# Loading self attention's projection weights in two column pieces, on one queue in order of use

## The chip, the cores and the metric

The kernel runs on one core of a Trainium2 chip. The metric is the device time of one execution in microseconds (us). A core has TensorE (PE), VectorE (DVE), ScalarE (ACT), GpSimd (POOL) and SyncE (SP), each with an instruction stream of its own; they meet only at semaphores. DMAs are issued here from the streams of SP and ACT.

## What is computed

Eight sequences of x (256 tokens x 160) and of a context (256 x 96) go through a transformer block (self attention, cross attention, a gated feed-forward), and its result through a second, smaller cross attention. The change touches only what feeds self attention:

```python
def cross_attention(x, ctx, wq, wk, wv, wo, bo):
    q = jnp.einsum('bne,ef->bnf', x, wq).reshape(B, N, HEADS, DHEAD).transpose(0, 2, 1, 3)
    k = jnp.einsum('bme,ef->bmf', ctx, wk).reshape(B, M, HEADS, DHEAD).transpose(0, 2, 1, 3)
    v = jnp.einsum('bme,ef->bmf', ctx, wv).reshape(B, M, HEADS, DHEAD).transpose(0, 2, 1, 3)
    scores = jnp.einsum('bhnd,bhmd->bhnm', q, k) * SCALE
    attn = jax.nn.softmax(scores, axis=-1)
    out = jnp.einsum('bhnm,bhmd->bhnd', attn, v)
    out = out.transpose(0, 2, 1, 3).reshape(B, N, HEADS * DHEAD)
    return jnp.einsum('bnf,fe->bne', out, wo) + bo

x = cross_attention(layer_norm(x, g1, be1), layer_norm(x, g1, be1), wq1, wk1, wv1, wo1, bo1) + x
x = cross_attention(layer_norm(x, g2, be2), context, wq2, wk2, wv2, wo2, bo2) + x
return geglu_ff(layer_norm(x, g3, be3), w_ff1, b_ff1, w_ff2, b_ff2) + x
```

There are 20 heads of 64, so wq1, wk1 and wv1 are 160 x 1280, all fp32.

## The kernel before

**Split weights.** A projection is computed as a sum of products of rounded (fp32r) high parts and low parts (`split_product`): w_hi x_hi + w_lo x_hi + w_hi x_lo, and one product for the 32 rows of the 160 that do not fit in 128 partitions (w_st x_st, 96 rows: high, low, high). So each weight is staged as it is loaded, and then split: w_hi is a rounded copy of the 128 main rows, w_lo is staging minus w_hi (on VectorE, two SBUF operands), w_st is a rounded copy of the 96 stacked rows, and 32 of those rows get a low part (on VectorE). Each of these runs over all 1280 columns for Wq, Wk, Wv of self attention. In the opening, ACT makes w_hi (`split_high`, line 507), POOL makes w_st (line 472), and VectorE makes the low parts (`split_low`, lines 651 and 656). Staging lies in buffers that are used later: val_buf, prob, pT and f_h (lines 302 to 304).

**Order of DMAs.** ACT's queue carries the three weights, then w_ctx (both context weights) and wo (output weights of both attentions). SP's queue carries x of the first batch, col, row, ctx and the small ones, and then x of the next two batches. col holds the vectors for the affine of the layer norm, row the bias rows, for whose arrival POOL waits before its first normalisation.

**The opening.** VectorE normalises x (xn), TensorE transposes it (ln0T), VectorE applies the affine (xaff), ACT and VectorE make x_hi, x_lo and x_st. TensorE waits until both Wq and Wk are split in full (line 1187), and then fills the banks pa and pb with qk0 and qk1.

**Slots.** The rest is a list of slots, written by hand as tables (`FIRST`, `SECOND`, ...). A slot of self attention handles a pair of heads. Its words name the fill of bank pa, the fill of bank pb, and extra steps, each with the batch's offset. "qk4" projects columns 512 to 639 to queries and keys of heads 8 and 9; "v2" projects columns 512 to 767 to the values of heads 8 to 11; "ctx" transposes the context; "wctx0" and "wctx1" split the first and second context weight (1280 columns each). In a slot TensorE does: the scores of the pair (s_bank), values times probabilities of the pair two slots back (o_bank), the fills, the transposes of the pair one slot back (t_bank), the output projection (y_bank). VectorE does: the row maxima nmax, the copy oT, rinv, and what the fills need (qk_lo, the copy to val_buf). ACT does: the copies pT of the pair two slots back, then the exps (prob), then qk_hi. POOL normalises prob (line 438). TensorE's scores of a slot wait for the exps of the slot before; o_bank waits for pT.

The first ten slots are those of `FIRST`; slot 0 starts at 28.4 us, slot 1 at 32.6, slot 2 at 37.0, slot 3 at 43.0, slot 4 at 48.6, slot 5 at 54.0, slot 6 at 58.7 and slot 7 at 65.2 us of the profile.

Of the kernel before, what the change touches and what calls it, by code (L numbers as in the profile page):

```python
# [200 lines left out]
def build(nc, x, ctx, w_main, w_rem, w_ctx, w_o, w_f2, wq_p, wk_p, wv_p, wqca_p, wkca_p, wvca_p,  # L201
          wout_p, cols, rows, expand, mask_k, mask_v, out):
    es = ExitStack()
    with es:
# [133 lines left out]
        MAIN = {W_Q1: 1, W_K1: 2, W_V1: 3, W_CTX: 4, W_Q2: 6, W_F1: 8}  # L338
        REST = {W_Q1: 1, W_K1: 2, W_V1: 3, W_Q2: 4, W_F1: 6}
        DONE = {W_Q1: 2, W_K1: 4, W_V1: 6, W_CTX: 8, W_Q2: 12, W_F1: 16}  # L340
# [929 lines left out]
```

## Time and profile before

| what | us |
|---|---|
| median of 3 runs (1187.91 to 1194.83) | 1188.65 |
| the profiled execution | 1184.23 |
| its span | 1182.3 |

One execution was profiled. The span runs from its first to its last instruction, and the execution's own time is 1.9 us longer. Durations and starts below are all from this execution; its time is 4.4 us under the median of the three runs. Sums are made against 1184.23.

How to read the rows: a row of the timeline gives the start, the duration (of one instruction or, with xN, of N merged ones), the engine, the source line, the operation, what it writes <- what it reads, the shapes, and in brackets the idle time of the engine just before it and what ended it. PEld is the loading of weights into TensorE, PE the matmuls. Matmuls overlap, so starts matter more than durations there. PEclk is the granted clock of TensorE as a share of the full one. A DMA's "us to landing" runs from its issue to its landing.

### The profile page before, as it was taken

The numbers are of one execution on the slowest core, as the hardware profiler recorded it, in microseconds if no ns is written. First come the engines' busy times: TensorE is split into PE (matmuls) and PEld (weight loads), VectorE is DVE, ScalarE is ACT, GpSimd is POOL, SyncE is SP. The second block draws the span as 40 slices with busy tenths as digits, with TensorE's granted clock in tenths as the row PEclk, the third lists the DMA queues.
The fourth block names the chain that finished last, engine by engine and source line by source line (L and its number), as shares of the span: only waits on it lengthen the run. The fifth ranks groups of instructions, "written<-read, shape, count | busy, mean of one in ns | idle before, by whom it ended". The sixth has DMA issues, their size and how long they took to land.

```text
span 1182.3 us, 26064 instructions
## 1 busy us (share of the span) xinstructions
PE 1083.2 (92%) x9264; PEld 876.9 (74%) x9264; DVE 762.5 (64%) x1888; ACT 811.9 (69%) x2584; POOL 518.9 (44%) x563
## 2 busy tenths in 40 slices
PE   2988999999989999899999999899998999999876
PEld 1877877888768787786778877687777878877554
DVE  7787667766765666757766576765666566565543
ACT  2777776776576676766668677776678658677644
POOL 4444444545343444444445354444445435344423
PEclk9999999999999999999999999999899999999988
DMA  9010000000000000000000000000000000000000
GB/s 283 2 62 21 2 1 5 1 2 7 5 1 12 2 1 6 1 13 1 1 5 2 13 1 2 5 7 7 1 5 2 7 2 1 1 7 2 1 6 6
DMA packets 12773, 15.15 MB, mean 13 GB/s; under 512 B 3140, under 2 KB 11080, under 8 KB 12648
## 3 DMA queue, kind: packets, MB, share of 16 engines
q10 hardware_dynamic: 4064, 8.36, 2.2%
q1 hardware_dynamic: 8584, 5.13, 1.6%
q8 instruction: 77, 1.26, 0.4%
q14 instruction: 48, 0.39, 0.1%
HBM read 12.18 MB, written 1.31 MB: 11 GB/s over the span
## 4 chain that ended last, share of the span: by engine, by line
PE 65%; ACT 15%; DVE 13%; issue 6%; DMA 0%; POOL 0%; POOLq 0%; ACTq 0%; DVEq 0%
PE o_bank L1033 12%; PE s_bank L990 11%; PE t_bank L1005 10%; PE pa L943 8%; ACT prob L528 8%; PE y_bank L1051 6%; PE pb L943 5%; DVE nmax L689 4%; ACT pT L541 3%; PE pa L951 3%; PE pb L1117 2%; PE pb L951 2%; DVE qk_lo L760 2%; ACT qk_hi L553 2%; DVE x_st L754 1%
## 5 line engine op out<-in xcount | busy, mean ns | idle before, releaser
L438 POOL TENSOR_TENSOR prob<-prob,rinv 128x512 f32<-128x512 f32 (+2 forms) x448 | 430.8, 982 | 620.5 <-DVE rinv L697 620.4
L528 ACT ACTIVATE prob<-s_bank,nmax 128x256 f32<-128x256 f32 (+2 forms) x832 | 384.3, 473 | 283.0 <-DVE nmax L689 244.6
L689 DVE TENSOR_REDUCE nmax<-s_bank 128x2 f32<-128x512 f32 (+1 forms) x384 | 246.5, 684 | 115.4 <-PE s_bank L990 113.7
L541 ACT ACTIVATE pT<-t_bank 128x512 f32<-128x512 f32 (+1 forms) x448 | 228.7, 573 | 29.8 <-PE t_bank L1005 29.4
L1005 PE MATMUL t_bank<-ident,prob 128*128 128x128 f32 (+2 forms) x1664 | 221.6, 275 | 1.0 <-ACT pT L541 0.8
L1033 PE MATMUL o_bank<-pT,val_buf 128*64 128x256 f32 x1280 | 173.8, 392 | 25.8 <-ACT pT L541 25.4
L1005 PEld LDWEIGHTS t_bank<-ident,prob 128*128 128x128 f32 (+2 forms) x1664 | 190.6, 143 | 8.8 <-issue 3.9
L528 ACT ACTIVATION_READ_ACCUMULATOR prob<-s_bank,nmax 128x1 f32 (+1 forms) x832 | 169.0, 203 | 0.0
L697 DVE RECIPROCAL rinv<-rsum 128x2 f32<-128x2 f32 (+1 forms) x448 | 71.6, 162 | 143.4 <-ACT prob L528 141.2
L760 DVE TENSOR_TENSOR qk_lo<-pa,qk_hi 128x512 fp32r<-128x512 f32 x155 | 107.1, 691 | 56.9 <-ACT qk_hi L553 56.9
L1033 PEld LDWEIGHTS o_bank<-pT,val_buf 128*64 128x64 f32 x1280 | 77.6, 136 | 78.5 <-ACT pT L541 40.1
L990 PE MATMUL s_bank<-qk_hi 64*128 64x256 f32 x640 | 107.1, 331 | 13.0 <-ACT prob L528 12.7
L1051 PE MATMUL y_bank<-wo,oT 128*128 128x160 f32 x640 | 114.2, 301 | 0.0
L553 ACT ACTIVATE qk_hi<-pa 128x512 fp32r<-128x512 f32 x155 | 94.1, 607 | 16.1 <-PE pa L943 14.0
L943 PE MATMUL pa<-x_hi,w_hi 128*128 128x256 f32 x238 | 80.2, 337 | 17.4 <-DVE w_st L656 12.8
L1051 PEld LDWEIGHTS y_bank<-wo,oT 128*128 128x128 f32 x640 | 92.2, 191 | 0.0
L990 PEld LDWEIGHTS s_bank<-qk_hi 64*128 64x128 f32 x640 | 60.3, 185 | 41.3 <-issue 21.4
L990 PE MATMUL s_bank<-qk_hi,qk_lo 64*128 64x256 f32 x640 | 90.4, 278 | 0.0
L990 PE MATMUL s_bank<-qk_lo,qk_hi 64*128 64x256 f32 x640 | 90.0, 277 | 0.0
L943 PEld LDWEIGHTS pa<-x_hi,w_hi 128*128 128x128 f32 x238 | 45.1, 189 | 59.9 <-issue 41.6
L706 DVE COPY oT<-o_bank 128x256 f32<-128x256 f32 x160 | 66.7, 417 | 7.5 <-PE o_bank L1033 7.1
L943 PE MATMUL pa<-x_st,w_st 96*128 96x256 f32 x238 | 67.9, 285 | 0.0
(227 smaller groups left out, 1899.8 us busy)
## 6 DMA issues: line engine op xcount, KB each, us to landing
wo<-in_w_o ACTq DMA_DIRECT2D x1, 1600.0 KB, 24.1
xs<-in_x SPq DMA_DIRECT2D x8, 160.0 KB, 2.3
second_buf<-in_w_main ACTq DMA_DIRECT2D x2, 640.0 KB, 4.4
out<-o_sb SPq DMA_DIRECT2D x8, 160.0 KB, 1.9
second_buf<-in_w_ctx ACTq DMA_DIRECT2D x1, 960.0 KB, 16.2
second_buf<-in_w_rem ACTq DMA_DIRECT2D x2, 480.0 KB, 5.5
ctx_in<-in_ctx SPq DMA_DIRECT2D x8, 96.0 KB, 2.0
val_buf<-in_w_main ACTq DMA_DIRECT2D x1, 640.0 KB, 4.3
```

Source lines behind the costliest of these rows:

```text
L438: pool.tensor_tensor(p, p, r, ALU.mult).then_inc(sems["norm_ready"], 1)
L528: last = act.activation(prob[0:min(q, P), i % RING, t * k:t * k + k], s_bank[i % 2][0:min(q, P), t * TOK:t * TOK + k], ACT.Exp, bias=nmax[ ...
L541: act.activation(pT[:, i % RINGT, :, 0:q], src, ACT.Copy).then_inc(sems["pT_ready"], 1)
L553: act.activation(qk_place(qk_hi, name), qk_source(name, b), ACT.Copy).then_inc(sems["qk_hi_ready"], 1)
L689: dve.tensor_reduce(nmax[:, i % RINGT, :], s_bank[i % 2][:, :].rearrange("p (t k) -> p t k", t=2)[:, :, 0:k], AX.X, ALU.max, negate=True). ...
L697: dve.reciprocal(rinv[0:q, i % RINGT, 0:t], rsum[0:q, i % RINGT, 0:t]).then_inc(sems["recip_ready"], 1)
L760: dve.tensor_tensor(qk_place(qk_lo, name), qk_source(name, b), qk_place(qk_hi, name).bitcast(F32), ALU.subtract)\
L943: last = pe.matmul(out_ap, l, r, start=(n == 0), stop=(n == 3))
L990: last[u] = pe.matmul(s_bank[u][0:CTX if kind == "ca" else P, t * TOK:t * TOK + k], q, ks, start=(n == 0), stop=(n == parts - 1))
L1005: last = pe.transpose(tb[0:kk, c * q + t * P:c * q + t * P + qq], prob[0:qq, i % RING, t * k + c * P:t * k + c * P + kk], ident[0:qq, 0:qq])
L1033: last = pe.matmul(o_bank[rows_, 0:q], v, pT[0:kk, i % RINGT, c, 0:q], start=(c == 0), stop=(c == 1), skip_group_check=True)
L1051: last = pe.matmul(y_bank[:, t * DIM:(t + 1) * DIM], oT[:, (n * PAIRS + pair) % 2, t * P:(t + 1) * P], wo[:, a * PAIRS + pair, :], start=( ...
```

## The change

Wq, Wk and Wv of self attention are loaded in two pieces of columns, 0 to 511 and 512 to 1279, each piece as a main part (128 rows) and a stacked part (96 rows). All pieces go on SP's queue behind x: the three first pieces, then the three second ones. Behind them stand the first half of wo, ctx, row, w_ctx, the second half of wo, and the small ones. ACT's queue keeps col alone. Wk's staging moves from prob to f_g and f_w.

w_st is now split on ACT, next to w_hi, and no longer on POOL. TensorE waits for the first pieces of Wq and Wk before qk0, for their second pieces before qk4, for the first piece of Wv before v0 and for its second before v2. The second pieces are split late: Wq's on ACT ahead of the take of qk0, and on VectorE between the takes of qk0 and qk1 and in slot 0; Wk's ahead of and in slots 0 and 1; Wv's in slots 1 to 3. In the table v2, v3 and v4 go from slots 2, 3, 4 to 4, 5, 7, ctx from slot 5 to 2, wctx0 from slot 2 to 3. ACT's copies pT of units 0, 2 and 4 wait in addition until the staging under them has been read.

```diff
-    ("self", 0, ["qk2+0 v0+0", "qk3+0 v1+0 res0+0", "qk4+0 v2+0 wctx0+0", "qk5+0 v3+0", "qk6+0 v4+0 stats0+1 wctx1+0",
-                 "qk7+0 ctx+0 var0+1 lq2+0", "qk8+0 qk9+0 rows0+1", "- ln0T+1 res0+1 wq20+0", "qk0+1 v0+1", "qk1+1 v1+1 wq21+0"]),
+    ("self", 0, ["qk2+0 v0+0 wk1+0", "qk3+0 v1+0 res0+0 wk1r+0 wv1+0", "qk4+0 ctx+0 wv1r+0", "qk5+0 - wctx0+0 wv1m+0", "qk6+0 v2+0 stats0+1 wctx1+0",
+                 "qk7+0 v3+0 var0+1 lq2+0", "qk8+0 qk9+0 rows0+1", "v4+0 ln0T+1 res0+1 wq20+0", "qk0+1 v0+1", "qk1+1 v1+1 wq21+0"]),
...
+        PIECE = (slice(0, 4 * P), slice(4 * P, INNER))
...
+        PIECES = [(W_Q1, 0), (W_K1, 0), (W_V1, 0), (W_Q1, 1), (W_K1, 1), (W_V1, 1)]
...
             load_x(0)
-            with nc.allow_non_contiguous_dma(reason="vectors and padded heads"):
-                sp.dma_start(col[:], cols).then_inc(cols_loaded, 16)
+            with nc.allow_non_contiguous_dma(reason="vectors, pieces of weights and padded heads"):
+                for i, c in PIECES:
+                    load_piece(i, c)
+                load_wo(0)
+                load_ctx(0)
                 sp.dma_start(row[:], rows.to_broadcast([P, 4, DIM])).then_inc(rows_loaded, 16)
-                load_ctx(0)
+                sp.dma_start(stage_ctx.rearrange("p (a n) -> p a n", a=2), w_ctx.rearrange("a p n -> p a n"))\
+                  .then_inc(w_loaded[W_CTX], 16)
+                load_wo(1)
                 load_ca(0)
...
-            for i in (W_Q1, W_K1, W_V1):
-                pool.wait_ge(w_loaded[i], 32)
-                pool.tensor_scalar(w_st[:, i, :], stage[i][1], DH ** -0.5 if i == W_Q1 else 1.0, None, ALU.mult)\
-                    .then_inc(w_st_ready, 1)
             pool.wait_ge(rows_loaded, 16)
...
-            for i in (W_Q1, W_K1, W_V1):
-                split_high(i)
-                if i == W_Q1:
-                    high_halves(0, 0)
+            split_high(W_Q1, 0)
+            split_high(W_K1, 0)
+            high_halves(0, 0)
+            split_high(W_V1, 0)
+            split_high(W_Q1, 1)
             take_high("qk0", 0)
             take_high("qk1", 0)
+            split_high(W_K1, 1)
...
             fill("pb", "ln0T", 0)
-            pe.wait_ge(w_lo_ready, DONE[W_K1])
             fill("pa", "qk0", 0)
             fill("pb", "qk1", 0)
```

How the instructions stand. VectorE, from x_lo of the opening to the first rinv, before:

```order
L750 TENSOR_TENSOR x_lo<-xaff,x_hi 128x256
L754 TENSOR_TENSOR x_st<-xaff,x_st 32x256
L651 SCALAR_TENSOR_TENSOR w_lo<-val_buf,w_hi 128x1280
L656 SCALAR_TENSOR_TENSOR w_st<-val_buf,w_st 32x1280
L651 SCALAR_TENSOR_TENSOR w_lo<-prob,w_hi 128x1280
L656 SCALAR_TENSOR_TENSOR w_st<-f_h,w_st 32x1280
L651 SCALAR_TENSOR_TENSOR w_lo<-pT,w_hi 128x1280
L656 SCALAR_TENSOR_TENSOR w_st<-pT,w_st 32x1280
L760 TENSOR_TENSOR qk_lo<-pa,qk_hi 128x512
L760 TENSOR_TENSOR qk_lo<-pb,qk_hi 128x512
L689 TENSOR_REDUCE nmax<-s_bank 128x2 x2
L697 RECIPROCAL rinv<-rsum 128x2 x2
```

VectorE, from the last xn instruction to the same take of qk0, now:

```order
L671 SCALAR_TENSOR_TENSOR w_lo<-val_buf,w_hi 128x512
L766 TENSOR_SCALAR xaff<-pb,col 128x256
L768 TENSOR_SCALAR xaff<-pb,col 96x256
L680 SCALAR_TENSOR_TENSOR w_st<-val_buf,w_st 32x512
L671 SCALAR_TENSOR_TENSOR w_lo<-f_g,w_hi 128x512
L680 SCALAR_TENSOR_TENSOR w_st<-f_h,w_st 32x512
L774 TENSOR_TENSOR x_lo<-xaff,x_hi 128x256
L778 TENSOR_TENSOR x_st<-xaff,x_st 32x256
L671 SCALAR_TENSOR_TENSOR w_lo<-pT,w_hi 128x512
L680 SCALAR_TENSOR_TENSOR w_st<-pT,w_st 32x512
L784 TENSOR_TENSOR qk_lo<-pa,qk_hi 128x512
```

Four full-width splits stood between x_lo and the moment at which TensorE could start; now three of 512 columns stand ahead of x_lo, and one more ahead of xaff.

VectorE in slot 0 and at the start of slot 1, now (before, nmax, rinv, qk_lo and the copy to val_buf followed each other without the splits of 768 columns):

```order
L713 TENSOR_REDUCE nmax<-s_bank 128x2 x2
L680 SCALAR_TENSOR_TENSOR w_st<-val_buf,w_st 32x768
L721 RECIPROCAL rinv<-rsum 128x2 x2
L784 TENSOR_TENSOR qk_lo<-pa,qk_hi 128x512
L886 COPY val_buf<-pb 128x2x256
L671 SCALAR_TENSOR_TENSOR w_lo<-f_w,w_hi 128x768
L713 TENSOR_REDUCE nmax<-s_bank 128x2 x2
L680 SCALAR_TENSOR_TENSOR w_st<-f_h,w_st 32x768
```

w_st of Wq's second piece now stands ahead of slot 0's rinv, w_lo of Wk's between the copy of v0 and slot 1's nmax, and w_st of Wk's ahead of slot 1's rinv.

ACT, from slot 0's exps to slot 2's, before:

```order
L528 ACTIVATE prob,rsum<-s_bank,nmax 128x256 x4
L553 ACTIVATE qk_hi<-pa 128x512
L528 ACTIVATE prob,rsum<-s_bank,nmax 128x256 x4
L553 ACTIVATE qk_hi<-pa 128x512
L541 ACTIVATE pT<-t_bank 128x512 x2
L528 ACTIVATE prob,rsum<-s_bank,nmax 128x256 x4
```

ACT, the same stretch now:

```order
L543 ACTIVATE prob,rsum<-s_bank,nmax 128x256 x4
L569 ACTIVATE qk_hi<-pa 128x512
L543 ACTIVATE prob,rsum<-s_bank,nmax 128x256 x4
L569 ACTIVATE qk_hi<-pa 128x512
L521 ACTIVATE w_hi<-pT 128x768
L522 ACTIVATE w_st<-pT 96x768
L557 ACTIVATE pT<-t_bank 128x512 x2
```

The two splits of Wv's second piece now stand between the exps of slot 1 and the pT copies that slot 2's o_bank waits for.

## Rows read from the trace of the kernel before

**Rows 1.** The page's part 1: busy time, share of the span, instructions of each engine

```profile
PE 1083.2 (92%) x9264; PEld 876.9 (74%) x9264; DVE 762.5 (64%) x1888; ACT 811.9 (69%) x2584; POOL 518.9 (44%) x563
```

**Rows 2.** Windows: stretch, length, busy PE, PEld, DVE, ACT, POOL, PEclk, DMA share, GB/s

```profile
0.00:20.00 20.00, 1.35 (x4) 0.53 (x4) 12.62 (x16) 5.82 (x6) 12.57 (x12) 1.00 0.93 274
20.00:40.00 20.00, 13.85 (x104) 12.06 (x105) 15.85 (x22) 7.62 (x25) 5.58 (x6) 1.00 0.48 145
40.00:60.00 20.00, 19.70 (x177) 16.74 (x175) 14.39 (x31) 15.35 (x46) 8.15 (x8) 1.00 0.06 15
```

**Rows 3.** Timeline of the opening: start, us, engine, line, instruction, [idle before <-releaser]

```profile
5.41 0.55 DVE L715 BATCH_NORM_STATS2 stats<-xs 128x6 f32<-128x160 f32 x2 [5.41 <-DMA xs<-in_x]
...
7.35 0.35 DVE L731 TENSOR_SCALAR xn<-xs,mv_ln,rstd 128x128 f32<-128x128 f32 x1 [0.90 <-POOL rstd L443]
...
7.63 3.45 POOL L472 TENSOR_SCALAR w_st<-val_buf 96x1280 fp32r<-96x1280 f32 x1 [0.39 <-DMA val_buf<-in_w_rem]
7.89 3.27 DVE L731 TENSOR_SCALAR xn<-xs,mv_ln,rstd 128x128 f32<-128x128 f32 x1
...
12.02 0.54 DVE L742 TENSOR_SCALAR xaff<-pb,col 128x256 f32<-128x256 f32 x1 [0.86 <-PE pb L1101]
...
13.05 2.36 DVE L750 TENSOR_TENSOR x_lo<-xaff,x_hi 128x256 fp32r<-128x256 f32 x1
...
17.41 4.16 DVE L656 SCALAR_TENSOR_TENSOR w_st<-val_buf,w_st 32x1280 fp32r<-32x1280 f32 x1
...
23.12 1.48 DVE L656 SCALAR_TENSOR_TENSOR w_st<-f_h,w_st 32x1280 fp32r<-32x1280 f32 x1
...
24.66 0.58 PE L943 MATMUL pa<-x_hi,w_hi 128*128 128x256 f32 x1 [12.75 <-DVE w_st L656]
```

**Rows 4.** The page's part 6, DMA issues: KB each, median us to landing

```profile
xs<-in_x SPq DMA_DIRECT2D x8, 160.0 KB, 2.3
second_buf<-in_w_main ACTq DMA_DIRECT2D x2, 640.0 KB, 4.4
...
second_buf<-in_w_rem ACTq DMA_DIRECT2D x2, 480.0 KB, 5.5
```

**Rows 5.** Timeline, 80 to 84 us: half a weight split with POOL idle

```profile
82.49 0.82 DVE L670 SCALAR_TENSOR_TENSOR w_lo<-second_buf,w_hi 128x640 fp32r<-128x640 f32 x1
```

**Rows 6.** Timeline, 68 to 76 us: a slot that splits half a weight

```profile
69.18 1.07 DVE L750 TENSOR_TENSOR x_lo<-xaff,x_hi 128x256 fp32r<-128x256 f32 x1
...
69.34 0.73 ACT L517 ACTIVATE w_hi<-second_buf 128x640 fp32r<-128x640 f32 x1
...
69.97 0.73 ACT L518 ACTIVATE w_st<-second_buf 96x640 fp32r<-96x640 f32 x1
...
71.72 1.08 PE L1033 MATMUL o_bank<-pT,val_buf 128*64 128x256 f32 x8 [1.65 <-ACT pT L541]
```

**Rows 7.** Timeline: POOL's first normalisation, of slot 0

```profile
32.03 2.04 POOL L438 TENSOR_TENSOR prob<-prob,rinv 128x512 f32<-128x512 f32 x2 [11.35 <-DVE rinv L697]
```

**Rows 8.** Timeline, 33 to 39 us: slots 0 and 1, start of slot 2

```profile
33.72 0.68 DVE L862 COPY val_buf<-pb 128x512 f32<-128x512 f32 x1
...
34.32 1.28 DVE L689 TENSOR_REDUCE nmax<-s_bank 128x2 f32<-128x512 f32 x2
...
35.87 1.04 PE L1005 MATMUL t_bank<-ident,prob 128*128 128x128 f32 x8
...
37.33 1.10 ACT L541 ACTIVATE pT<-t_bank 128x512 f32<-128x512 f32 x2
...
38.49 1.08 PE L1033 MATMUL o_bank<-pT,val_buf 128*64 128x256 f32 x8 [0.49 <-ACT pT L541]
```

**Rows 9.** Chain of waits, 24 to 60 us: start, us, what (a value fill)

```profile
46.25 0.96 PE pb L943 x8
```

**Rows 10.** Timeline, 56 to 62 us: the context fill and a wait for pT

```profile
57.00 0.38 PE L1105 MATMUL pb<-ident,ctx_in 128*96 128x128 f32 x2
...
60.64 1.08 PE L1033 MATMUL o_bank<-pT,val_buf 128*64 128x256 f32 x8 [0.93 <-ACT pT L541]
```

More of the change, by code:

```diff
@@ L325, in build @@
         w_loaded = [es.enter_context(nc.semaphore(f"w_loaded{i}")) for i in range(NW + 1)]
+        piece_loaded = {(i, c): es.enter_context(nc.semaphore(f"piece_loaded{i}{c}"))
+                        for i in (W_Q1, W_K1, W_V1) for c in range(2)}
         cols_loaded, rows_loaded = sem("cols_loaded"), sem("rows_loaded")
-        wo_loaded, small_loaded = sem("wo_loaded"), sem("small_loaded")
+        wo_loaded = [es.enter_context(nc.semaphore(f"wo_loaded{a}")) for a in range(2)]
+        small_loaded = sem("small_loaded")
         w_hi_ready, w_st_ready, w_lo_ready = sem("w_hi_ready"), sem("w_st_ready"), sem("w_lo_ready")
@@ L337, in build @@
         W_CTX = NW
[L338 to L340 removed]
+        PIECES = [(W_Q1, 0), (W_K1, 0), (W_V1, 0), (W_Q1, 1), (W_K1, 1), (W_V1, 1)]
+        MAIN = {W_CTX: 7, W_Q2: 9, W_F1: 11}
+        REST = {W_Q2: 7, W_F1: 9}
+        DONE = {W_CTX: 14, W_Q2: 18, W_F1: 22}
         HALF = INNER // 2
@@ L494, in load_w, with split_high @@
                 act.dma_start(stage[i][1], w_rem[i]).then_inc(w_loaded[i], 16)
-            for i in (W_Q1, W_K1, W_V1):
-                load_w(i)
-            act.dma_start(stage_ctx.rearrange("p (a n) -> p a n", a=2), w_ctx.rearrange("a p n -> p a n"))\
-               .then_inc(w_loaded[W_CTX], 16)
-            act.dma_start(wo[:], w_o.rearrange("a (j p) e -> p (a j) e", p=P)).then_inc(wo_loaded, 16)
-            def split_high(i):
-                act.wait_ge(w_loaded[i], 32)
+            with nc.allow_non_contiguous_dma(reason="vectors"):
+                act.dma_start(col[:], cols).then_inc(cols_loaded, 16)
+            def split_high(i, c):
+                act.wait_ge(piece_loaded[i, c], 32)
+                main, rem = stage1[i]
                 sc = DH ** -0.5 if i == W_Q1 else 1.0
-                act.activation(w_hi[:, i, :], stage[i][0], ACT.Copy, scale=sc).then_inc(w_hi_ready, 1)
+                act.activation(w_hi[:, i, PIECE[c]], main[c], ACT.Copy, scale=sc).then_inc(w_hi_ready, 1)
+                act.activation(w_st[:, i, PIECE[c]], rem[:, PIECE[c]], ACT.Copy, scale=sc).then_inc(w_st_ready, 1)
             def split_high_ctx(half):
@@ L625, in _ @@
                     act.activation(s2[:], s2[:], ACT.Exp).then_inc(sems["s2_exp"], 1)
+                if slot.due("wv1") is not None:
+                    split_high(W_V1, 1)
                 for half in range(2):
@@ L896, in _ @@
                     take_o(ends_group(i - 2))
+                if slot.due("wk1") is not None:
+                    split_low_rows(W_Q1, 1)
+                if slot.due("wk1r") is not None:
+                    split_low_rows(W_K1, 1)
+                if slot.due("wv1r") is not None:
+                    split_low_rows(W_V1, 1)
+                if slot.due("wv1m") is not None:
+                    split_low(W_V1, 1)
                 for n in ff_after(i, 1):
@@ L922, in _ @@
                         ln_sums(k, slot.due(f"sum{k}"))
+                if slot.due("wk1") is not None:
+                    split_low(W_K1, 1)
                 for half in range(2):
@@ L1044, in project @@
                 n = Y_ORDER.index((kind, b))
-                if (kind, b, pair) == ("self", 0, 0):
-                    pe.wait_ge(wo_loaded, 16)
+                if b == 0 and pair == 0:
+                    pe.wait_ge(wo_loaded[a], 16)
                 pe.wait_ge(sems["o_ready"], g + 1)
@@ L1061, in fill @@
                     c = slice(int(name[2]) * P, (int(name[2]) + 1) * P)
+                    if (name, b) in (("qk0", 0), ("qk4", 0)):
+                        pe.wait_ge(w_lo_ready, 2 * PIECES.index((W_K1, int(name == "qk4"))) + 2)
                     pe.wait_ge(sems["lo_ready0"], 2 * b + 2)
```

51 lines of the change are left out of this document (33 added, 18 removed).

## The prediction

> **What bounds the kernel now.** I read the page's busy shares first: TensorE is busy 92% of the span, the other engines 44 to 74% [rows 1]. So over most of the run nothing but TensorE's own work sets the time, and this change takes none of that work away. The windows then show where TensorE is not busy: 1.35 of the first 20 us and 13.85 of the next 20, but 19.70 of the third 20 us [rows 2]. Some 24 us are open at the start, and only there can this change win.
>
> The timeline of the opening says what fills them [rows 3]. VectorE waits 5.41 us for x. It normalises from 7.35, but its third instruction, 0.35 us long when it is first issued, takes 3.27, ending when POOL's w_st split (7.63, 3.45 us) has ended. x_lo takes 2.36 and the first w_st 4.16, where the same instruction at 23.12 takes 1.48. So while POOL splits, VectorE stands: about 2.9 + 1.9 + 2.7 = 7.5 us. Then TensorE's first projection at 24.66 waits for all 1280 columns of Wq and Wk, the last of which is VectorE's w_st from 23.12.
>
> **The change, part by part: the opening.** x's DMA is now ahead of everything on SP's queue, and ACT's queue has only the small col. An x load by itself lands 2.3 us after issue [rows 4], so from 0.74 (its issue now) x is there at 3.0; with the weights right behind I take 3.3. The bounds are 3.0 and today's 5.4.
>
> From x to the first xn: 7.35 - 5.41 = 1.9, so 5.2. Four xn instructions without POOL beside them: 1.2 (today from 7.35 to about 11.1, less the 2.9), so 6.4. TensorE's transposes to the first xaff: today about 0.9 (to 12.02), so 7.3; the first piece of w_lo lies inside this. xaff to x_lo is 13.05 - 12.02 = 1.0, so 8.3. Price of a VectorE split: 0.82 for 640 columns [rows 5], 1.48 for 1280 [rows 3], that is 1.04 ns a column, so 0.68 for 512 and 0.95 for 768. After xaff stand three splits of 512 columns (w_st of Wq, w_lo and w_st of Wk), 2.0, so 10.3, and x_lo and x_st of 256 columns, 0.42 each by the same line, so 11.2. **TensorE starts at 11.2 in place of 24.66: 13.4 us earlier.** With x at 3.0 or at 5.4 it is 13.7 or 11.3.
>
> Is the data there? The DMA engines move 274 GB/s in the first 20 us [rows 2]. On a single queue by itself 640 KB land after 4.4 us and 480 KB, issued about 0.45 later, after 5.5 [rows 4]: these 480 KB need about 1.5 us behind the others, over 300 GB/s, so one queue is not slower than two. At 274, a first piece (448 KB) takes 1.7 and a second (672 KB) 2.5: first pieces at 4.7, 6.4 and 8.1, second at 10.6, 13.1 and 15.6, then half of wo, ctx, and row at about 20.2. ACT's splits: 0.73 for 640 columns [rows 6], so about 0.6 for 512 and 0.84 for 768. ACT has Wk's first piece split by 7.6, VectorE wants it from 9.0. All this hides under VectorE.
>
> One wait remains. POOL waits for row before its first normalisation. Today that one starts at 32.03, 7.4 after TensorE's start, and takes 2.04 [rows 7]; the transposes that use it start at 35.87, 11.2 after TensorE's start [rows 8]. From 11.2 these become 18.6 and 22.4. row at 20.2 + 2.04 = 22.2: just hidden. At 250 GB/s row comes at 22, and 1.8 us would show. I take nothing, and 1 us for the range.
>
> **The slots.** The second pieces go from the idle opening into slots where TensorE is busy nearly all the time, and what doesn't fit is given back.
> - Slot 0: w_lo of Wk's second piece, 0.95 on VectorE, stands between v0's copy (33.72 + 0.68 today) and the next nmax, which today starts at 34.32, as soon as the copy is done [rows 8]. All of it shows. It also reads two SBUF operands while POOL normalises, as x_lo does in the later slot: 1.07 in place of 0.42 [rows 6]. I take 1.0, up to 2.
> - Slot 1: ACT splits Wv's second piece (2 x 0.84) ahead of pT. TensorE already waits 0.49 there for pT [rows 8]. The nearest row is a later slot in which ACT splits 640 columns twice ahead of pT, and TensorE waits 1.65 [rows 6]. I take 1.7.
> - Slots 3 and 4: both wctx splits now stand in adjacent slots, the first beside Wv's w_lo. Slot 3 has one fill, so TensorE comes to slot 4 about 1 us sooner (a value fill is 0.96 [rows 9]), but VectorE doesn't: it has nmax 1.28 [rows 8], w_lo 0.95, wc_lo of 1280 columns 1.48 [rows 3], and oT, rinv and qk_lo, by the price a column about 1.4, in all 5.1 us. 1.0 shows, and about 0.5 more at slot 4's wc_lo, with pT behind it.
> - Value fills and the context fill are moved, not added. Slot 2 becomes 0.65 shorter (0.96 less about 0.3 for the context fill), slot 3 0.96, slot 5 0.65 longer, slot 7 0.96. Sum nothing; slot 7's v4 stands ahead of ln0T and so ahead of the affine that ACT and pT wait for, so no stall hides it.
> - Back comes the wait of 0.93 for pT after the context fill [rows 10], since ACT's two copies of it are now in a slot that has a wait anyway.
>
> Wq's second w_lo (0.95) stands between the takes of qk0 and qk1, where VectorE waits for ACT, and shows 0.1. The other VectorE splits (w_st of the three second pieces, ahead of rinv) delay rinv by about 0.45 each; POOL's result has over 1 us until the transposes, so I cost them at nothing. Without that cover they would cost 1.4.
>
> Given back: 1.0 + 1.7 + 1.5 - 0.9 = 3.3 us. Net 13.4 - 3.3 = **10.1 us**. After slot 7 nothing differs, and a lead once won stays. The profiled execution took 1184.23 us (span 1182.3); it becomes 1174.1. The median of the runs is 1188.65, 4.4 higher, so I forecast 1178.5 in its terms.
>
> The Trainium skill (SBUF — State Buffer, "Who interferes with whom") says that VectorE shares a pair of ports with GpSimd, as an exclusive lock for a whole instruction, where it reads two SBUF operands or runs a tensor_scalar in its two-port mode. The rows of 3.27, 2.36 and 4.16 agree. It speaks for the opening and against the slots: by it w_lo in slot 0 would wait out the rest of a normalisation (half of 2.04) and then take its full 0.95, so the give back would be up to 1.0 larger than my sum.
>
> **Rivals.**
> - *Slots hide more than I think.* For: VectorE and ACT are busy only 14.39 and 15.35 of the third 20 us [rows 2], and a light slot 2 follows. Against: the 1.65 [rows 6]. Giving back under 1.5 makes it 1174 to 1177 in the median's terms. Chance 0.2.
> - *Slots give back more, or x is no earlier.* Every moved split exposed, VectorE 5 x 0.95 + ACT 1.7, gives back 6.4; x at 5.4 takes 2.1. The result is 1181.5 to 1185. Chance 0.25.
> - *Slower: the one queue.* If the pieces on one queue don't overlap, row is late, and POOL's first normalisation with it. 4.85 MB stand up to and with row: at 274 GB/s it lands at 20.2, at 160 at 33, at 120 at 43. Normalising starts today at 32.03, with 35.87 - 34.07 = 1.8 us of slack to the transposes [rows 7, 8]; with 3.3 given back the kernel is slower once row lands after 32.0 + 1.8 - 3.3 = 30.5, which is 4.85 MB / 28.1 us = 173 GB/s or less. At 120 GB/s the loss is 43 - 30.5 = 12.5, so 1201. Against: the over 300 GB/s of a queue by itself [rows 4]. Chance 0.04.
> - *Pieces split no work at all*, TensorE still waiting for whole weights: no, qk0 to qk3 and v0, v1 lie in the first 512 columns. Then POOL's removal alone would win 7.5, 1181. Chance 0.01.
>
> The Trainium skill (DMA: Bandwidth & Descriptors, Measured) advises transfers of 1 MiB and more, with about 2 us fixed for each. If the fixed part were paid one after another, twelve pieces would make the third rival true. No row here shows such a thing.
>
> **How the numbers follow.** The case of the sum, 1177 to 1181, has 0.5. The range 1172.5 to 1184 takes in the first two rivals but their ends, the row wait of 1, and the port's 1. A change of 1% is 11.9 us, about what a measurement of this kernel can tell from no change. Faster by over 1% is below 1176.8: the first rival with its better half and part of the sum's lower edge, 0.27. Slower by over 1%: half of the third rival's, 0.03. Within: 0.70.
>
> **What would show it.** TensorE's first projection at 11.2 (10.6 to 13.3); no xn instruction over 0.4; row landing before 20.3; w_lo of Wk in slot 0 pushing nmax by about 1; TensorE waiting some 2 us for pT in slot 2. Slot 8 then starts about 10 us earlier than today, and the rest is a shifted copy. The forecast is wrong if row lands after 22, or if slots 0 to 7 give back under 1.5 or over 6.

## The result, and the profile after

| | before | after |
|---|---|---|
| median of 15 runs each, us | 1188.65 (1181.71 to 1197.19) | 1181.73 (1175.53 to 1190.21) |
| profiled execution (its span), us | 1184.23 (1182.3) | 1179.02 (1177.0) |
| mean granted clock of TensorE there | 0.984 | 0.974 |

The ratio after to before, over all runs, is 0.9927, 95% interval 0.9903 to 0.995: of 1188.65 that is 8.7 us less, with 5.9 to 11.5 in the interval. The two medians themselves lie 6.9 apart. The forecast was 1178.5 (10.1 less), range 1172.5 to 1184. The change is faster, by less than the 1% that was named as the bound.

Below is the page's part 1 of after, TensorE's row, and then its windows; [rows 1] and [rows 2] are their counterparts.

```profile
PE 1094.2 (93%) x9264; PEld 885.5 (75%) x9264; DVE 756.0 (64%) x1894; ACT 814.9 (69%) x2593; POOL 508.6 (43%) x560
```

```profile
0.00:20.00 20.00, 9.25 (x52) 8.01 (x54) 12.81 (x28) 11.82 (x24) 1.91 (x9) 1.00 0.94 249
20.00:40.00 20.00, 16.46 (x134) 12.90 (x132) 15.13 (x27) 13.42 (x39) 9.00 (x9) 0.91 0.68 176
40.00:60.00 20.00, 19.59 (x172) 16.61 (x169) 15.49 (x39) 14.11 (x44) 6.83 (x7) 1.00 0.18 59
```

TensorE does 7.9 us more in the first 20 us. It has the same 9264 matmuls and yet 11.0 us more busy time. The clock can account for that: one minus the granted clock, summed over the time, is 31.2 us in after and 19.4 in before, and the second window already shows 0.91 where it was 1.00. POOL has lost its weight splits: 1.91 us busy in place of 12.57.

The opening of after, from the timeline (counterpart of [rows 3]):

```profile
3.30 0.55 DVE L739 BATCH_NORM_STATS2 stats<-xs 128x6 f32<-128x160 f32 x2 [3.30 <-DMA xs<-in_x]
...
5.24 0.35 DVE L755 TENSOR_SCALAR xn<-xs,mv_ln,rstd 128x128 f32<-128x128 f32 x1 [0.90 <-POOL rstd L464]
5.50 0.37 DVE L756 TENSOR_SCALAR xn<-xs,mv_ln,rstd 128x96 f32<-128x96 f32 x1
...
6.16 0.63 ACT L521 ACTIVATE w_hi<-val_buf 128x512 fp32r<-128x512 f32 x1 [3.66 <-DMA val_buf<-in_w_rem]
...
6.82 0.69 DVE L671 SCALAR_TENSOR_TENSOR w_lo<-val_buf,w_hi 128x512 fp32r<-128x512 f32 x1 [0.41 <-ACT w_hi L521]
7.43 0.54 DVE L766 TENSOR_SCALAR xaff<-pb,col 128x256 f32<-128x256 f32 x1
...
8.17 4.74 SPq L397 DMA_DIRECT2D ctx_in<-in_ctx  x1
...
10.60 0.43 DVE L774 TENSOR_TENSOR x_lo<-xaff,x_hi 128x256 fp32r<-128x256 f32 x1
...
11.62 0.55 PE L981 MATMUL pa<-x_hi,w_hi 128*128 128x256 f32 x1 [4.46 <-DVE x_st L778]
...
12.95 0.64 SPq L408 DMA_DIRECT2D row<-in_rows  x1
```

The chain is the forecast one: x at 3.30, four short xn instructions, one piece of Wq under the transposes, xaff at 7.43, three splits of 512 columns, x_lo and x_st, TensorE at 11.62. Two things differ: w_lo waited 0.41 for ACT, whose piece had landed late (6.1); and SP's queue stood 4.74 us at the issue of ctx, so row was issued only at 12.95.

Where the lead (start in before less start in after) is lost is read from when TensorE starts the scores of each slot:

```
           first proj.  slot 0     1      2      3      4      5      6      7      8
before        24.66     28.42  32.64  37.02  43.03  48.56  54.02  58.73  65.18  69.09
after         11.62     15.30  19.70  24.94  33.21  37.71  44.06  50.00  55.45  60.37
lead          13.04     13.12  12.94  12.08   9.82  10.85   9.96   8.73   9.73   8.72
```

From slot 8 to about 400 us the lead stays 8.7 to 8.9. After that it moves only in stretches where one kernel or the other has half the clock, and ends at 4.9 in the last slots (5.2 in the whole time). So the change has given 8.7 us by 70 us, and of these 3.5 went later, in stretches of half clock. The stretch in which most is lost, slots 1 and 2, from the timeline of after:

```profile
21.37 0.95 DVE L671 SCALAR_TENSOR_TENSOR w_lo<-f_w,w_hi 128x768 fp32r<-128x768 f32 x1
...
23.55 1.48 DVE L680 SCALAR_TENSOR_TENSOR w_st<-f_h,w_st 32x768 fp32r<-32x768 f32 x1
```

```profile
22.16 2.06 POOL L459 TENSOR_TENSOR prob<-prob,rinv 128x512 f32<-128x512 f32 x2 [17.03 <-DMA row<-in_rows]
```

```profile
25.24 0.87 ACT L521 ACTIVATE w_hi<-pT 128x768 fp32r<-128x768 f32 x1
25.98 0.84 ACT L522 ACTIVATE w_st<-pT 96x768 fp32r<-96x768 f32 x1
```

```profile
23.27 0.66 PE L1043 MATMUL t_bank<-ident,prob 128*128 128x128 f32 x4 [0.19 <-POOL prob L459]
24.27 0.66 PE L1043 MATMUL t_bank<-ident,prob 128*128 128x128 f32 x4 [0.34 <-POOL prob L459]
...
27.84 1.89 PE L1071 MATMUL o_bank<-pT,val_buf 128*64 128x256 f32 x8 [1.92 <-ACT pT L557]
29.66 0.58 PE L981 MATMUL pa<-x_hi,w_hi 128*128 128x256 f32 x1
```

And its windows there:

```profile
26.00:28.00 2.00, 0.16 (x2) 0.16 (x4) 1.90 (x4) 2.00 (x5) 2.00 (x3) 0.99 1.15 375
28.00:30.00 2.00, 2.00 (x9) 0.88 (x8) 0.22 (x1) 1.60 (x8) 0.16 (x1) 0.50 1.09 256
30.00:32.00 2.00, 2.00 (x13) 2.00 (x13) 1.38 (x4) 0.32 (x1) 0.54 (x1) 0.65 0.83 205
```

Three costs stand here. POOL's first normalisation waited for row, and the transposes (t_bank) for POOL. o_bank waited 1.92 us for pT, behind ACT's two splits of Wv. Of these 0.49 were there before [rows 8], so the wait grew by 1.43, where the forecast gave back 1.7. Then the granted clock was 0.50, its level of 1.2 GHz, and the eight values matmuls took 1.89 us where the same group took 1.08 in [rows 8]. The last was in no term of the sum.

### The profile page after: what moved, and what is told of

Same layout as the page of the kernel before. It is cut to its first block, busy times and chain, and to the rows that moved or that the text cites. A ratio compares the mean times of both kernels' runs of the same rounds, so it can differ in the third digit from the quotient of the medians.

```text
span 1177.0 us, 26086 instructions
## 1 busy us (share of the span) xinstructions
PE 1094.2 (93%) x9264; PEld 885.5 (75%) x9264; DVE 756.0 (64%) x1894; ACT 814.9 (69%) x2593; POOL 508.6 (43%) x560
## 4 chain that ended last, share of the span: by engine, by line
PE 68%; ACT 14%; DVE 12%; issue 5%; DMA 0%; POOL 0%; POOLq 0%; SPq 0%; ACTq 0%; DVEq 0%
PE o_bank L1071 13%; PE s_bank L1028 11%; PE t_bank L1043 11%; PE pa L981 9%; ACT prob L543 8%; PE y_bank L1089 6%; PE pb L981 5%; DVE nmax L713 4%; PE pa L989 3%; ACT pT L557 3%; PE pb L1157 2%; PE pb L989 2%; ACT qk_hi L569 1%; PE pa L1169 1%; DVE qk_lo L784 1%
## 5 line engine op out<-in xcount | busy, mean ns | idle before, releaser
L557 ACT ACTIVATE pT<-t_bank 128x512 f32<-128x512 f32 (+1 forms) x448 | 228.8, 572 | 30.3 <-PE t_bank L1043 29.6
L1028 PE MATMUL s_bank<-qk_hi 64*128 64x256 f32 x640 | 107.6, 332 | 11.5 <-ACT prob L543 11.4
```

What stands on the lines that cost most here:

```text
L557: act.activation(pT[:, i % RINGT, :, 0:q], src, ACT.Copy).then_inc(sems["pT_ready"], 1)
L1028: last[u] = pe.matmul(s_bank[u][0:CTX if kind == "ca" else P, t * TOK:t * TOK + k], q, ks, start=(n == 0), stop=(n == parts - 1))
```

## The experiments

The question was what makes slots 1 and 2 dear, and what in the opening won the 13 us. Times of a single profile differ by several us with the clock, so the first eight are read by slot starts, in one profile each.

Slot starts are not free of TensorE's pace either. In every kernel its first projections start 0.21 us apart and the later ones 0.12, though PEclk reads 1.00 in those windows. In after the pace changes near 17.7 us:

```profile
17.25 0.41 PE L981 MATMUL pa<-x_hi,w_lo 128*128 128x256 f32 x1
17.47 0.41 PE L981 MATMUL pa<-x_lo,w_hi 128*128 128x256 f32 x1
...
17.95 0.28 PE L981 MATMUL pa<-x_hi,w_lo 128*128 128x256 f32 x1
18.07 0.28 PE L981 MATMUL pa<-x_lo,w_hi 128*128 128x256 f32 x1
```

That is 6.1 us behind TensorE's first projection. It is 4.9 in before and between 3.1 and 9.5 in the others, and slot 0 takes 4.0 to 5.3 us accordingly. So a difference of about 1 us at a single slot start is not yet an effect of an edit. Slots 3 to 7 take 27.16 to 27.20 us in the ten profiles of kernels that load in pieces, save the last with its fills first, against 26.06 in before.

**The same kernel again.** No edit.

> The changed kernel once more. Theory (the half-clock stretch in slot 2 follows from TensorE's 1.9 us wait for pT): slot 2 starts near 24.9, TensorE waits about 1.9 for pT, the granted clock falls to about 0.5 within 1 us behind that wait, slot 3 starts at 33.2 and slot 8 near 60.4. Rival (the clock fell by chance at that place, as it does elsewhere in the run): the wait is there, the clock stays at 1.00, slot 3 starts near 31.6 and slot 8 near 58.8.

TensorE 11.55, slot 2 at 27.05, slot 3 at 32.84, slot 8 at 60.00. POOL's row and TensorE's two transposes, from the timeline:

```profile
23.21 3.75 POOL L459 TENSOR_TENSOR prob<-prob,rinv 128x512 f32<-128x512 f32 x3 [17.99 <-DMA row<-in_rows]
```

```profile
24.31 0.66 PE L1043 MATMUL t_bank<-ident,prob 128*128 128x128 f32 x4 [1.34 <-POOL prob L459]
26.02 1.10 PE L1043 MATMUL t_bank<-ident,prob 128*128 128x128 f32 x4 [1.05 <-POOL prob L459]
```

row came 1.05 us later than in the first profile. The transposes then waited 1.34 and 1.05 and the wait for pT, which both theories had expected, had gone; the clock was 0.52 from 26 to 28 us and 0.63 from 28 to 30. Two causes thus stand in one place: whichever is later shows. A third stands beside row. VectorE's w_st of Wk's second piece met POOL's first normalisation, and each held the other up. w_st, 0.95 by itself, took 1.64:

```profile
23.43 1.64 DVE L680 SCALAR_TENSOR_TENSOR w_st<-f_h,w_st 32x768 fp32r<-32x768 f32 x1
```

POOL's three instructions in the row above took 3.75; two take 2.04 [rows 7], so three by themselves would take 3.1. The one held up is the second, from 24.21, with 1.75 instead of 1.04. The second transposes waited for it, so 0.7 of their 1.05 is VectorE's split.

**row issued early.** Ahead of Wv's second piece, wo and ctx.

```diff
                     load_piece(i, c)
+                    if (i, c) == (W_K1, 1):
+                        sp.dma_start(row[:], rows.to_broadcast([P, 4, DIM])).then_inc(rows_loaded, 16)
                 load_wo(0)
                 load_ctx(0)
-                sp.dma_start(row[:], rows.to_broadcast([P, 4, DIM])).then_inc(rows_loaded, 16)
```

> row's DMA goes from behind ctx to right behind Wk's second piece. Rival theory (the lateness of row, 22.1, is what slots 1 and 2 pay for): POOL's first normalisation starts at 19.5 in place of 22.16, slot 2 starts about 0.9 earlier, near 24.0, and the wait for pT in slot 2 falls under 1 us. Main theory (ACT's splits of Wv ahead of pT are the cause): slot 2 starts 0.5 to 0.9 earlier but the wait for pT stays at 1.5 us or more, and slot 8 is within 0.9 of 60.4, near 59.6.

TensorE's wait in slot 2 and the windows behind it:

```profile
28.39 1.98 PE L1072 MATMUL o_bank<-pT,val_buf 128*64 128x256 f32 x8 [1.93 <-ACT pT L558]
```

```profile
28.00:30.00 2.00, 1.61 (x8) 0.77 (x8) 0.44 (x1) 2.00 (x9) 0.18 (x1) 0.50 0.95 306
30.00:32.00 2.00, 2.00 (x10) 1.71 (x8) 1.53 (x4) 0.15 (x2) 0.00 (x0) 0.50 0.82 221
32.00:34.00 2.00, 2.00 (x11) 1.99 (x11) 1.03 (x5) 1.45 (x4) 1.91 (x2) 0.50 0.41 112
```

POOL no longer waited for row (it began at 20.02, released by VectorE), and slot 1 took 4.49 us in place of 5.24. But o_bank waited 1.93, as the theory of ACT's splits had it, and half clock lasted from 28 to 34. Slot 3 began at 35.09, slot 8 at 62.26 (expected 59.6): later than unedited. What made it later is the pace and not row: the slow matmuls of the opening lasted until 20.9 us here (17.7 in after), so slot 1 began at 21.00 (19.70), and slot 2, with half clock for twice as long, took 9.60 (8.27). Why the pace was slower for longer is open.

**Wv's split in slot 0.** ACT's two splits move from slot 1 to slot 0.

```diff
-    ("self", 0, ["qk2+0 v0+0 wk1+0", "qk3+0 v1+0 res0+0 wk1r+0 wv1+0", "qk4+0 ctx+0 wv1r+0", "qk5+0 - wctx0+0 wv1m+0", "qk6+0 v2+0 stats0+1 wctx1+0",
+    ("self", 0, ["qk2+0 v0+0 wk1+0 wv1+0", "qk3+0 v1+0 res0+0 wk1r+0", "qk4+0 ctx+0 wv1r+0", "qk5+0 - wctx0+0 wv1m+0", "qk6+0 v2+0 stats0+1 wctx1+0",
```

> ACT splits Wv's second piece in slot 0, where it has a gap of 2.7 us before slot 1's exps, in place of slot 1, ahead of pT. Main theory: the wait for pT in slot 2 falls from 1.92 to under 0.5, the clock stays at 1.00, slot 3 starts 2.5 to 3.5 earlier (near 30.2) and slot 8 near 57.5. Rival (row's lateness): slot 2 unchanged, the wait stays over 1.5, slot 8 near 60.4.

No wait for pT was left, but row landed at 23.1 again, the transposes waited 0.99 and 1.05, and the clock was 0.50 from 28 to 30. Slot 3 at 32.84, slot 8 at 60.01, as in the unchanged repeat, where about 30.2 and 57.5 had been expected.

**TensorE kept busy in the wait.** Fourteen matmuls into the free bank pa ahead of the values of slot 2; they write only what the next fill overwrites.

```diff
+                if i == 2:
+                    wait_pos(pe, "pa_taken", number("qk3", 0))
+                    for _ in range(14):
+                        pe.matmul(fill_bank["pa"][:, 0:TOK], w_hi[:, W_Q1, 0:P], x_hi[:, 0, :], start=True, stop=True)
                 if ended is not None:
                     values(ended)
```

> 14 extra matmuls of Wq's first 128 columns into bank pa stand between slot 2's scores and its wait for pT; the bank is overwritten by the next fill, so the output is the same. They fill about 1.7 of the 1.9 us wait. Main theory (idle TensorE costs the clock): the clock stays at 1.00, values and fills run at full speed, slot 3 starts 1.5 to 2 earlier than 33.2 although the wait for pT ends at the same time, slot 8 near 58.7. Rival (the clock falls by chance or for another reason): slot 3 at 33.2 or later.

Timeline and windows:

```profile
25.82 1.90 PE L1237 MATMUL pa<-x_hi,w_hi 128*128 128x256 f32 x14
27.66 1.08 PE L1071 MATMUL o_bank<-pT,val_buf 128*64 128x256 f32 x8
```

```profile
26.00:28.00 2.00, 2.00 (x18) 1.80 (x20) 1.56 (x3) 2.00 (x6) 2.00 (x3) 1.00 1.14 374
28.00:30.00 2.00, 2.00 (x19) 1.54 (x16) 1.18 (x2) 1.27 (x7) 0.07 (x1) 1.00 0.97 262
```

row landed at 22.0, as in the first profile of after. The values started at 27.66 in place of 27.84, so pT was hardly earlier, but the clock stayed at 1.00, the eight matmuls took 1.08 instead of 1.89, and slot 3 began at 31.46 instead of 33.21, slot 8 at 58.63 (expected 58.7). Of the 1.75 us at slot 3, 0.18 is the earlier start of slot 2. That prices the half clock behind the wait: 1.57 us.

**Both: row early and Wv in slot 0.** The two edits above together.

> Both edits together: row right behind Wk's second piece, and Wv's second piece split on ACT in slot 0. So far either wait of TensorE, the one for row through the transposes or the one for pT, was enough for the clock to fall. Theory (two waits, each of which covers the other): no wait over 0.6 us in slots 1 and 2, the clock stays at 1.00 from 22 to 34, slot 2 starts near 24.0, slot 3 near 29.6 and slot 8 near 56.8. Rival (the clock falls in this stretch whatever TensorE does, or a third wait stands behind): slot 3 at 31 or later, slot 8 at 58.4 or later.

TensorE in slot 2, and a window from slot 0 to slot 8:

```profile
24.46 0.39 PE L1029 MATMUL s_bank<-qk_hi 64*128 64x256 f32 x2 [1.11 <-ACT prob L544]
...
25.92 1.08 PE L1072 MATMUL o_bank<-pT,val_buf 128*64 128x256 f32 x8 [0.48 <-ACT pT L558]
```

```profile
16.00:60.00 44.00, 38.54 (x342) 32.22 (x342) 36.61 (x76) 33.62 (x98) 19.03 (x19) 1.00 0.46 129
```

Slot 2 at 24.46, slot 3 at 29.72, slot 8 at 56.92, where 24.0, 29.6 and 56.8 had been expected. Neither edit alone brought slot 8 forward (62.26 and 60.01); together they won 3.45 over the first profile, 3.1 and 2.6 over its two repeats (60.00 above, 59.51 below), and the lead is 12.17. Two waits that cover each other have to go together. A third wait was left against the expectation of none over 0.6: 1.11 for the exps of slot 1, which come late because w_lo of Wk's second piece stands ahead of their nmax. Slot 1 took 5.37, 1.0 more than before, as the forecast had it. This run's whole time was 1185.83 all the same, at a mean clock of 0.963.

**Before, with w_st on ACT.** Only POOL's part of the change: the kernel before, its DMAs as they were.

```diff
-            for i in (W_Q1, W_K1, W_V1):
-                pool.wait_ge(w_loaded[i], 32)
-                pool.tensor_scalar(w_st[:, i, :], stage[i][1], DH ** -0.5 if i == W_Q1 else 1.0, None, ALU.mult)\
-                    .then_inc(w_st_ready, 1)
...
                 act.activation(w_hi[:, i, :], stage[i][0], ACT.Copy, scale=sc).then_inc(w_hi_ready, 1)
+                act.activation(w_st[:, i, :], stage[i][1], ACT.Copy, scale=sc).then_inc(w_st_ready, 1)
```

> The kernel before, with its three w_st splits (whole weights) on ACT in place of POOL and nothing else changed. Theory (VectorE stood for 7.5 us behind POOL's splits): xn, x_lo and w_st on VectorE take 0.35, 0.43 and 1.49; TensorE's first projection starts at 17 to 17.7 in place of 24.66, and slot 8 near 62. Rival (those waits hid behind the arrival of the weights): ACT becomes the chain, TensorE starts at 21 or later.

VectorE's instructions and TensorE's start, from the timeline:

```profile
8.09 0.34 DVE L728 TENSOR_SCALAR xn<-xs,mv_ln,rstd 128x128 f32<-128x128 f32 x1
...
10.59 0.42 DVE L747 TENSOR_TENSOR x_lo<-xaff,x_hi 128x256 fp32r<-128x256 f32 x1
...
13.02 1.48 DVE L653 SCALAR_TENSOR_TENSOR w_st<-val_buf,w_st 32x1280 fp32r<-32x1280 f32 x1
```

```profile
17.59 0.58 PE L940 MATMUL pa<-x_hi,w_hi 128*128 128x256 f32 x1 [8.13 <-DVE w_st L653]
```

0.34, 0.42 and 1.48 in place of 3.27, 2.36 and 4.16 [rows 3]: VectorE stood only because POOL was splitting. TensorE starts 7.07 us earlier, of the 7.5 that the forecast counted, and slot 8 6.07 (6.75 in the timed profile below, whose slow pace ended 3.1 us behind TensorE's start instead of 8.9). The Trainium skill (SBUF — State Buffer, "Who interferes with whom") calls the port pair of the two engines an exclusive lock that blocks the later one fully; by that rule the three had to fall back to their own lengths, and they did.

**After, with the first pieces' w_st on POOL.** The same edit from the other side: POOL splits w_st of the first pieces, ACT only that of the second.

```diff
+            for i in (W_Q1, W_K1, W_V1):
+                pool.wait_ge(piece_loaded[i, 0], 32)
+                pool.tensor_scalar(w_st[:, i, PIECE[0]], stage1[i][1][:, PIECE[0]], DH ** -0.5 if i == W_Q1 else 1.0, None, ALU.mult)\
+                    .then_inc(w_st_pool, 1)
...
-                act.activation(w_st[:, i, PIECE[c]], rem[:, PIECE[c]], ACT.Copy, scale=sc).then_inc(w_st_ready, 1)
+                if c == 1:
+                    act.activation(w_st[:, i, PIECE[c]], rem[:, PIECE[c]], ACT.Copy, scale=sc).then_inc(w_st_ready, 1)
```

> The changed kernel with w_st of the three first pieces (512 columns each) back on POOL. Theory (the pieces bring most, POOL's splits cost VectorE only what they overlap): POOL takes about 1.4 each, VectorE waits for it in two of its splits, TensorE starts 0.7 to 2 later than 11.5, at 12.2 to 13.5. Rival (taking the splits from POOL is what brings the opening its time): TensorE starts after 15.

TensorE at 12.56, 0.94 later. With x early and short pieces POOL's splits (1.51, 1.82 and 1.48 us) begin at 6.05, when three of the four xn have begun, and cost VectorE little: w_lo 0.87 (0.69), w_st 1.08 (0.68). So what moving w_st off POOL is worth depends on the rest: 7.1 us alone, 0.9 when the pieces are there. The two parts of the change overlap.

**The stacked parts on ACT's queue.**

```diff
-                sp.dma_start(rem[:, PIECE[c]], w_rem[i][:, PIECE[c]]).then_inc(piece_loaded[i, c], 16)
...
                 act.dma_start(col[:], cols).then_inc(cols_loaded, 16)
+                for i, c in PIECES:
+                    act.dma_start(stage1[i][1][:, PIECE[c]], w_rem[i][:, PIECE[c]]).then_inc(piece_loaded[i, c], 16)
```

> The stacked part of each piece goes from SP's queue to ACT's, the main part stays; the order of use is kept on both. If one queue moves as much as two: first pieces land at about 6.1, 7.5 and 9.4 as before, row within 1 us of 22.1 or 23.2, TensorE starts at 11.5. If the single queue holds the data back: first pieces land 1 us earlier, row before 20.5, and slot 2 starts near 24. Against it: ACT issues 7 DMAs of 0.45 us ahead of its table load, so its first split cannot start before about 5.2, still ahead of the data.

```profile
11.62 0.55 PE L982 MATMUL pa<-x_hi,w_hi 128*128 128x256 f32 x1 [4.39 <-DVE x_st L779]
```

```profile
19.94 2.04 POOL L458 TENSOR_TENSOR prob<-prob,rinv 128x512 f32<-128x512 f32 x2 [14.74 <-DMA row<-in_rows]
```

TensorE starts at 11.62 either way, so the single queue cost the opening nothing. But the data came earlier. The last stacked piece of weights was there at 15.5; on one queue, in six profiles with the same order, at 17.5 to 18.5. In the first 10 us 239 GB/s were moved, on one queue 210 to 229 in ten profiles. By what was expected before the run, row at 19.9 (2.2 to 3.3 earlier) says that the single queue does hold the later data back. It won nothing: POOL's normalisation, no longer late, now stood beside w_lo of Wk's second piece, which took 1.76 in place of 0.95, and slot 2 began at 25.41 (against 24.94 and 27.05) behind a wait of 1.79 for the exps:

```profile
25.41 0.39 PE L1029 MATMUL s_bank<-qk_hi 64*128 64x256 f32 x2 [1.79 <-ACT prob L544]
```

Then o_bank waited 1.93 for pT, and the clock was 0.50 from about 26 to 33.

The Trainium skill (DMA: Bandwidth & Descriptors, "Issuing engines are not separate DMA queues") says that a second issuing engine saves only the time of the issue. TensorE's start agrees. So does the last piece, issued 2.5 us earlier and landed 2.1 earlier. row landed 2.2 earlier, though its issue ended only 1.2 earlier (12.4 instead of 13.6). One profile cannot tell the earlier issue from a faster pair of queues.

**Timed.** After again; both edits; and the kernel before with w_st on ACT, in five rounds beside 25 runs of before (median 1189.94).

> The changed kernel, timed. So far its 15 runs follow the mean granted clock closely: 1177.6 us at 0.977, 1190.2 at 0.959. Theory (the lead won by slot 8, 8.8 us, stays, and what differs from run to run is how much half clock falls into it): 6 to 10 us under the kernel before in the median, and slot 8 at 60.0 to 60.4. Rival (the kernel gives back part of the lead later because it runs at half clock more often): median gain under 6.

> row early and Wv split in slot 0, timed. Its single look had slot 8 at 56.92, 12.2 ahead of the kernel before, and yet 1185.8 us at a mean clock of 0.963. Theory: the median is 9 to 14 us under the kernel before and 2 to 5 under the changed kernel. Rival (a lead in the opening is given back as half clock later): no less than the changed kernel.

> The kernel before with only w_st moved from POOL to ACT, timed. Its single look had slot 8 at 63.02, 6.1 ahead, without any half clock in the opening. Theory: 5 to 7 us under the kernel before. Rival (clock losses): under 3.

```
                              median us (runs)   ratio to before, 95%       slot 8   mean clock
after                         1181.60 (11)       0.9920 (0.9892 to 0.9949)  59.51    0.9705
row early, Wv in slot 0       1178.64 (9)        0.9908 (0.9872 to 0.9943)  56.89    0.9701
before, w_st on ACT           1181.85 (12)       0.9938 (0.9910 to 0.9967)  62.34    0.9737
```

All three beat before; among themselves the intervals overlap. Against before, the three medians are 8.3, 11.3 and 8.1 us lower, where 6 to 10, 9 to 14 and 5 to 7 had been expected. The 2.6 us that the two edits win at slot 8 is within what the runs differ by. Most of the result is to be had by one move, ACT in place of POOL: 6.1 to 6.8 us of lead at slot 8, where after has 8.7 to 9.6.

What the runs differ by goes with the clock. Over the runs of each kernel the time goes with the mean granted clock (correlation 0.93 or more in size), by 7 to 9 us for 0.01. By those lines, at the same clock of 0.972, before takes 1190.9 and after 1180.2: 10.7 less. That agrees with the 8.7 to 9.6 of slot 8 and the 1.6 lost to half clock in slot 2. With both edits it is 12.3 less (12.2 at slot 8), with w_st on ACT alone 7.0 (6.1 to 6.8). The mean clock of after was lower than that of before (0.9705 against 0.9731 over the 25 runs), worth some 2 us, but that difference is not clear of the spread of the runs.

**Fills ahead of values as well.** Both edits, and in slots 2, 4 and 8 the fills stand before the values.

```diff
-                if ended is not None:
+                if ended is not None and i not in (2, 4, 8):
                     values(ended)
                 for bank_name, name, b in slot.fills:
                     fill(bank_name, name, b)
+                if ended is not None and i in (2, 4, 8):
+                    values(ended)
```

> row early, Wv in slot 0, and in slots 2, 4 and 8 TensorE runs the fills ahead of the values that wait for pT (0.48, 0.67 and 1.44 us). Theory: slots 2 and 4 give their waits back, slot 8 starts at 55.7 to 56.0 in place of 56.92; slot 8 itself is bound by VectorE's split and the exps behind it, so slot 9 starts only about 1 earlier than 64.25; median 1 us under the timed kernel without this. Rival (the values come later, so oT, rinv and POOL come later): slot 8 at 56.9 or later.

Slot 8 at 57.38, not 55.7 to 56.0 as expected: slot 2's wait had gone, but the values come later, so do oT, rinv and POOL (39.58), and slot 5 got a wait in its place. The 0.46 by which slot 8 is later than without this edit is the slower pace of slot 0 here: from slot 1 to slot 8 both kernels take 37.8 us, so the edit neither won nor lost. Slot 5's wait:

```profile
42.47 1.08 PE L1072 MATMUL o_bank<-pT,val_buf 128*64 128x256 f32 x8 [1.03 <-ACT pT L558]
```

Six runs had a median of 1176.40 (1170.26 to 1182.17), ratio 0.9876 (0.9837 to 0.9915). That is the best median here, but its mean clock was the highest too (0.9742), and at 0.972 it would be 1178.2, the same as the version without this edit (1178.6). The reordering is not shown to help.

## Why the prediction came out as it did

The time lies in the range and the sign is right; 1181.73 is 3.2 over the forecast and 0.7 above the upper end of the sum's own case (1177 to 1181), at the lower edge of the rival in which the slots give back more. At slot 8 the slots had given back 4.3 us (4.0 and 3.6 in the two repeats) for the 3.3 of the sum. That the time still lies in the range is owed to its width, not to every step.

- **The opening, right.** TensorE at 11.62 (forecast 11.2), from x at 3.30 (3.3), xn 0.35 to 0.37, xaff 7.43 (7.3), splits of 0.68 and 0.95. Won: 13.04 for 13.4. Of the miss 0.1 stands at xaff, behind w_lo, and 0.3 between xaff and TensorE's start (4.19 for 3.9).
- **The DMA rate, mis-sized.** The sum took 274 GB/s from before's first 20 us. After moved 221 GB/s in its first 10 us and 278 in the next 10. First pieces were there at 6.1, 7.5 and 9.4 (forecast 4.7, 6.4, 8.1), second at 12.1, 14.9 and 17.6 (10.6, 13.1, 15.6), and row at 22.1 to 23.1 in place of 20.2. The first pieces were hardly earlier with two queues (6.0, 7.3 and 9.0), so the slow first 10 us are not the single queue's. The later ones were: the last came at 15.5 and row at 19.9, so "one queue is not slower than two" did not hold in the one profile that tests it. What the shorter rows of the pieces add is not tested. Whether the 4.74 us that SP's queue stood at one issue put row off is not shown either, since ctx, ahead of it on the queue, landed only at 20.3. The weights were still covered; the step "just hidden" for row was wrong. The text had priced the case ("1.8 us would show" with row at 22), but kept it out of the sum, and had named a row after 22 as the sign of a wrong forecast; that sign came.
- **VectorE's w_st ahead of rinv, costed at nothing: wrong in slot 1, by another way.** The cover was to be the time POOL has in hand between rinv and the transposes. That held: rinv came late (25.06, behind a w_st of 1.48), but the transposes that needed it (31.70) waited for nothing. What the sum left out is that w_st can hold POOL up. In both repeats POOL's instruction took 1.75 beside it instead of 1.04, and the transposes of slot 1 waited for that.
- **w_lo of Wk's second piece, right at 1.0, and spared the port by luck.** In the kernel with both edits slot 1 is 1.0 longer than before. In after, w_lo (21.37 to 22.3) was nearly over when POOL, late by row, began at 22.16. With two queues and row on time it took 1.76, and with the first w_st on POOL 1.83: the 0.8 to 0.9 more that the forecast had allowed for outside its sum.
- **Slot 1's Wv split on ACT, right; what followed was missing.** The wait was 1.92, that is 1.43 more than before, for 1.7. But the sum priced the wait alone, and behind it came half clock, worth 1.57 us by the run with TensorE kept busy. This omitted term is the miss: the lead at slot 8 is 8.72 where 10.1 was forecast, and of these 1.4 us slot 2 alone takes 1.2 (it cost 2.26, forecast 1.7 less 0.65) and the opening 0.4.
- **Slots 0 and 1, right in sum in the first profile (1.0 for 1.0), slots 3 to 7 in all (1.10 for 1.25).** In the two repeats slots 0 and 1 cost 3.1 and 2.6, for row and POOL, and slot 2 gave 0.2 back: the cost moves between neighbouring slots with row's landing. Slot 3 is 1.03 shorter (0.96), slots 4 and 5 together 2.12 longer (1.5 and 0.65), slot 6 is 1.00 shorter, since the old wait of 0.93 behind the context fill is gone (0.9), and slot 7 is 1.01 longer, v4 standing ahead of ln0T (0.96).
- **"After slot 7 nothing differs, and a lead once won stays": wrong for the profiled execution.** It holds to 400 us. Then 3.5 us go in half clock. Over the timed runs this share is some 2 us and not clear of their spread.
- **The rivals.** The single queue as a loss did not come: row at 22 to 23 is far from the 30.5 of break-even, and two queues start TensorE no sooner, though the later pieces landed 2 us earlier with them. "POOL's removal alone would win 7.5" was nearly right as a number (7.07 at TensorE's start, about 6 at slot 8), which makes the pieces and the early x worth less than their share of the chain suggests.

## What to carry to other kernels

Work moved out of an idle opening costs in a busy slot what it keeps TensorE waiting, and it may cost the clock behind the wait as well; price both, and look for a second wait under the first, since here neither of two cures brought slot 8 forward alone and both together won 2.6 to 3.5 us. Before staging weights in pieces, look whether the engine that waits is held by another one: moving w_st from POOL to ACT alone gave most of the gain. When the clock differs between runs, compare kernels by when named work starts ahead of the first half-clock stretch, not by one total; look at the spacing of the first matmuls too, and repeat the profile.
